# An expert's second layer: rounded weights and their rests side by side in one product of 512 columns

## The chip, the cores and the metric

The kernel runs on one core of one Trainium2 chip. The metric is the device time of one execution in microseconds (us), the median of several runs. A profile is one execution, recorded by the hardware profiler.

## The reference, cut to what matters

64 sequences of 128 tokens, 256 features each. First comes a gated cross attention, then a mixture of experts in which each of 8 experts picks its 1,024 best tokens of all 8,192. The change touches only the experts' second layer.

```python
scores = (x_flat @ Wg.T).T                      # 8 x 8192
top_vals, token_idx = jax.lax.top_k(scores, capacity)     # capacity 1024
token_w = jax.nn.softmax(top_vals, axis=-1)
xg = x_flat[token_idx]
h = jax.nn.silu(jnp.einsum('eic,ehc->eih', xg, W1)) * jnp.einsum('eic,ehc->eih', xg, W3)
y = jnp.einsum('eih,ech->eic', h, W2) * token_w[..., None]
out = jnp.zeros_like(x_flat).at[token_idx.reshape(-1)].add(y.reshape(-1, c))
x = x + jnp.tanh(g_ffn[0]) * out
```

## The kernel before, in words

`attention` computes the attention and leaves the rows of every token in DRAM. `choose_and_run` then finds the chosen tokens, and runs the 8 experts one after the other. There is no planner: each engine's queue is written out by hand, and the engines meet at semaphores.

TensorE multiplies in a rounded format (fp32r). So that no precision is lost, each operand is kept as two tensors, the rounded value (`hi`) and the rest that rounding left (`lo`), and a product is the sum of three: hi by hi, hi by lo, lo by hi.

One expert `e` on TensorE:

- `hidden(e, n)`, n = 0 to 7: the two first layers, 4 blocks of 128 hidden features for each half of 512 tokens. Each `products` call is 6 products of 512 columns (L1833). ScalarE takes the silu (L1499), VectorE multiplies (`gate`, L1698), ScalarE rounds (L1505) and VectorE makes the rest (`product_lo`, L1704).
- `down(e, st)`, st = 0 to 7: the second layer for a tile of 128 tokens. There are 12 products of 256 columns (L1874), for each of 4 blocks f of hidden features `hid_hi` by `w_hi`, `hid_hi` by `w_lo`, `hid_lo` by `w_hi`, all summed in the first 256 columns of the bank `y_ps[st % 2]`. Every product loads its own stationary operand of 128 columns. In a program's names a row reads `bank<-w_lo,hid_hi`.
- between the `down` tiles: transposes of the next expert's tokens after tiles 0, 2, 3 and 5 (L1821), and after tiles 0, 1 and 2 the small products `picks` for the expert after the next (L1810), where there is one.

Tile `st` may start when the bank that it shares with tile st - 2 has been emptied, that is, after `y_out` of tile st - 2. ScalarE empties it: `y_copy` (L1511) multiplies by the token's weight while it copies 256 columns to `y[st]`. GpSimd then adds `y[st]` to the output rows in DRAM by an indirect DMA (L1452), eight for an expert, one after the other.

ScalarE's queue behind the `down` tiles is: `y_copy` 0, `tokens_hi` (L1488, rounds the transposed tokens), `y_copy` 1, 2, `tokens_hi`, 3, `tokens_hi`, 4, `weigh` (L1494, the next expert's softmax: a table load and an exponential), `y_copy` 5, `tokens_hi`, 6, 7. VectorE's is: `product_lo` of the last block, `raw` (L1685), in experts 1 and 3 also `place_slots` (L1635, L1637), then three `positions` (L1646, each with a read of its accumulator), `tokens_lo` (L1677, the rest of the transposed tokens), three `positions`, `tokens_lo`, two `positions`, two `list_of` (L1655), `tokens_lo`, `tokens_lo`.

Of the kernel before, what the change touches and what calls it, by code (L numbers as in the profile page):

```python
# [27 lines left out]
F32R = mybir.dt.float32r  # L28
I32 = mybir.dt.int32
U32 = mybir.dt.uint32  # L30
ALU = mybir.AluOpType
# [3 lines left out]
P = 128  # L35
D = 256
# [4 lines left out]
KD = D // P  # L41
# [5 lines left out]
F = 512  # L47
# [87 lines left out]
def wait(eng, sem, value):  # L135

    if value > 0:
        eng.wait_ge(sem, value)
# [1122 lines left out]
def choose_and_run(nc, ctx, w, rows, scores_t, g_f, w1_t, w3_t, w2_t, out):  # L1261
# [3 lines left out]
    ST = CAP // P  # L1265
# [7 lines left out]
    FT = F // P  # L1273
# [3 lines left out]
    def sb(name, shape, dt=F32):  # L1277
        return ctx.enter_context(nc.sbuf_tensor(name, shape, dt))

    def sem(name):  # L1280
        return ctx.enter_context(nc.semaphore(name))
# [35 lines left out]
    raw_w = [[w1[p], w3[p], w2[p]] for p in range(2)]  # L1317
    x_hi = [sb(f"x_hi{p}", [P, KD, CAP], F32R) for p in range(2)]
    x_lo = [sb(f"x_lo{p}", [P, KD, CAP], F32R) for p in range(2)]
    w_hi = [[sb(f"w{i}_hi{p}", [P, KD, F], F32R) for i in (1, 3)] + [sb(f"w2_hi{p}", [P, FT, D], F32R)] for p in range(2)]  # L1320
    w_lo = [[sb(f"w{i}_lo{p}", [P, KD, F], F32R) for i in (1, 3)] + [sb(f"w2_lo{p}", [P, FT, D], F32R)] for p in range(2)]
    raw_s, e_s, sum_s, inv = sb("raw_s", [P, ST]), sb("e_s", [P, ST]), sb("sum_s", [P, 1]), sb("inv", [P, 1])
    weight = [sb(f"weight{p}", [P, ST]) for p in range(2)]
    act_h = [sb(f"act_h{i}", [P, SPAN]) for i in range(4)]
    hid_hi = [sb(f"hid_hi{i}", [P, FT, SPAN], F32R) for i in range(HT)]
    hid_lo = [sb(f"hid_lo{i}", [P, FT, SPAN], F32R) for i in range(HT)]
    y = [sb(f"y_{i}", [P, D]) for i in range(ST)]
# [3 lines left out]
    t_ps, h1_ps, y_ps, h3_ps = banks[1:3], banks[3:5], banks[5:7], [banks[7], banks[0]]  # L1331
# [4 lines left out]
    def pick_ps(n):  # L1336

        if n < ST + TT:
            return banks[3 + n % PICK_RING][:, 0:P + 1]
        i = n % ST if n >= 2 * ST else n - ST - TT  # L1340
        b = later_ps[i // 3] if n >= 2 * ST else y_ps[i // 3]
        return b[:, (i % 3) * (P + 1):(i % 3 + 1) * (P + 1)]
# [16 lines left out]
    s_raw, s_es, z_done, s_inv, s_wt = sem("s_raw"), sem("s_es"), sem("z_done"), sem("s_inv"), sem("s_wt")  # L1359
    h1_done, h3_done, silu_done, gate_done = sem("h1_done"), sem("h3_done"), sem("silu_done"), sem("gate_done")  # L1360
    hid_hi_done, hid_lo_done = sem("hid_hi_done"), sem("hid_lo_done")
    y_done, y_out = sem("y_done"), sem("y_out")
    s_add = [sem(f"s_add{i}") for i in range(ST)]

    def sync(sp):
# [26 lines left out]
    def gpsimd(pool):  # L1392
# [53 lines left out]
        def add(e):  # L1446
            for st in range(ST):
                wait(pool, s_add[st], 16 * e)
            pool.wait_ge(s_idx_add, e + 1)
            for st in range(ST):  # L1450
                pool.wait_ge(y_out, ST * e + st + 1)
                pool.indirect_dma_start(out[:, :], bass.IndirectOffsetOnAxis(ap=idx_add[e % 2][:, st:st + 1], axis=0),  # L1452
                                        y[st][:], None, compute_op=ALU.add).then_inc(s_add[st], 16)

# [86 lines left out]
    def vector(dve):  # L1541
# [97 lines left out]
        def positions(e, sts):  # L1639
            if e < E:  # L1640
                for st in sts:
                    n = ST * e + st
                    dve.wait_ge(s_pick, n + 1 if n < ST + TT else ST * e + sts[-1] + 1)
                    wait(dve, s_pos, n - 1)
                    g = pick_ps(n)
                    dve.tensor_scalar(cnt_junk[n % 2][:], g[:, 0:P], slot_of[:, st:st + 1], g[:, P:P + 1],  # L1646
                                      ALU.is_le, ALU.add, accum_out=pos[:, n:n + 1]).then_inc(s_pos, 1)

        def list_of(e, h):
            if e < E:  # L1650
                for i in range(HT):
                    wait(dve, s_xg[e % 2][i], 16 * TT * (e // 2))
                dve.wait_ge(s_pos, ST * e + (h + 1) * TT)
                cols = slice(h * TT, (h + 1) * TT)
                dve.tensor_copy(idx[e % 2][:, cols], pos[:, ST * e + h * TT:ST * e + (h + 1) * TT]).then_inc(s_idx, 1)  # L1655

        def list_to_add(e):
            for st in range(ST):
                wait(dve, s_add[st], 16 * (e - 1))
            dve.tensor_copy(idx_add[e % 2][:], pos[:, ST * e:ST * (e + 1)]).then_inc(s_idx_add, 1)  # L1660
# [10 lines left out]
        def tokens_lo(e, i):  # L1671
            if e < E:
                k, h = i % KD, i // KD
                dve.wait_ge(x_hi_done, TRANS * e + i + 1)
                wait(dve, h3_done, HID * (e - 1))
                cols = slice(h * SPAN, (h + 1) * SPAN)
                dve.tensor_tensor(x_lo[e % 2][:, k, cols], t_ps[i % 2][:, 0:SPAN], x_hi[e % 2][:, k, cols].bitcast(F32),  # L1677
                                  ALU.subtract).then_inc(t_out, 1)

        def raw(e):  # L1680
            if e < E:
                for h in range(HT):
                    dve.wait_ge(s_xg[e % 2][h], 16 * TT * (e // 2 + 1))
                wait(dve, s_es, e)
                dve.tensor_copy(raw_s[:].unsqueeze(2), xg[e % 2][:, :, D + e:D + e + 1]).then_inc(s_raw, 1)  # L1685

        def weights(e):
# [4 lines left out]
            wait(dve, y_out, ST * (e - 1))  # L1692
            dve.tensor_scalar(weight[e % 2][:], e_s[:], inv[:, 0:1], gf[:, 0:1], ALU.mult, ALU.mult).then_inc(s_wt, 1)

        def gate(e, n):
            dve.wait_ge(h3_done, HID * e + n + 1)
            dve.wait_ge(silu_done, HID * e + n + 1)
            dve.tensor_tensor(act_h[n % 4][:], act_h[n % 4][:], h3_ps[n % 2][:, 0:SPAN], ALU.mult).then_inc(gate_done, 1)  # L1698

        def product_lo(e, n):  # L1700
            dve.wait_ge(hid_hi_done, HID * e + n + 1)
            if n % FT == 0:
                wait(dve, y_done, ST * (e - 1) + (n // FT + 1) * TT)
            dve.tensor_tensor(hid_lo[n // FT][:, n % FT, :], act_h[n % 4][:], hid_hi[n // FT][:, n % FT, :].bitcast(F32),  # L1704
                              ALU.subtract).then_inc(hid_lo_done, 1)
# [18 lines left out]
        for e in range(E):  # L1724
            lag = 2 if e == 0 else 1
            a = PAIR_OF.get(e)
            for n in range(HID):
                if (e, n) == (0, 2):
                    tokens_lo(0, 2)
                    tokens_lo(0, 3)  # L1730
                    raw(0)
                gate(e, n)
                if a is not None and n == 5:
                    choose(a)
                if n > 0:
                    product_lo(e, n - 1)
                if e == 0 and n == 1:
                    positions(1, range(TT, TT + 3))
                if e == 0 and n == 2:
                    positions(1, range(TT + 3, ST))  # L1740
                    list_of(1, 1)
                if n == (3 if e == 0 else 1):
                    weights(e)
                if n == 3:
                    list_to_add(e)
                if a is not None and n == 1:
                    rank_tied(a)
                if n - lag in SPLIT_AT:
                    weights_lo(e + 1, SPLIT_AT[n - lag])
            product_lo(e, HID - 1)  # L1750
            raw(e + 1)
            if a is not None:
                place_slots(a)
            positions(e + 2, range(0, 3))
            tokens_lo(e + 1, 0)
            positions(e + 2, range(3, 6))
            tokens_lo(e + 1, 1)
            positions(e + 2, range(6, ST))
            for h in range(HT):
                list_of(e + 2, h)  # L1760
            tokens_lo(e + 1, 2)
            tokens_lo(e + 1, 3)

    def tensor(pe):

# [2 lines left out]
        for r in range(ROUNDS):  # L1768
            if r == 1:
# [9 lines left out]
                  start=True, stop=True).then_inc(s_th_ps, 1)  # L1779
# [43 lines left out]

        def total(e):
            pe.wait_ge(s_es, e + 1)
            wait(pe, y_out, ST * e)
            pe.matmul(z_ps, ones[:], sum_s[:], start=True, stop=True).then_inc(z_done, 1)

        def products(ps, e, i, f, h):
# [33 lines left out]
        def down(e, st):  # L1863
            h, t = st // TT, slice((st % TT) * P, (st % TT + 1) * P)
            pe.wait_ge(hid_lo_done, HID * e + (h + 1) * FT)
            pe.wait_ge(w_lo_done, 3 * e + 3)
            if e == 0 and st == 0:
                pe.wait_ge(s_pos, 2 * ST)
            if st == 1:
                pe.wait_ge(s_inv, e + 1)  # L1870
            wait(pe, y_out, ST * e + st - 1)
            passes_ = [(h_, w_, f) for f in range(FT) for h_, w_ in ((hid_hi, w_hi), (hid_hi, w_lo), (hid_lo, w_hi))]
            for n, (h_, w_, f) in enumerate(passes_):
                mm = pe.matmul(y_ps[st % 2][:, 0:D], h_[h][:, f, t], w_[e % 2][2][:, f, :], start=(n == 0), stop=(n == len(passes_) - 1))  # L1874
            mm.then_inc(y_done, 1)

        def busy(ps, n):
# [156 lines left out]
```

## Time and profile before

| | |
|---|---|
| median of 3 runs | 828.48 us (827.77 to 828.51) |
| the profiled execution, its own time | 828.76 us |
| its span in the trace | 827.0 us |
| outside the span | 1.76 us |
| TensorE busy | 757.6 us (92% of the span) |
| VectorE busy | 565.8 us (68%) |
| ScalarE busy | 513.6 us (62%) |
| GpSimd busy | 367.3 us (44%) |
| the experts, from the first `down` tile to the last | 548.7 to 813.7 us |

A busy time is the sum over an engine's instructions. Products overlap each other in the array, so the distance from one product's start to the next is what a product costs, and its own duration is longer than that.

### The profile page before, as it was taken

The page shows a single profiled execution, that of the slowest core. Times are in us where ns is not written, and L with a number is a line of the kernel's source. Part 1 is how long each engine was busy: PE and PEld are TensorE (multiplying, and loading weights), DVE is VectorE, ACT ScalarE, POOL GpSimd, SP SyncE. Part 2 cuts the span into 40 slices and gives each one's busy share as a digit, 9 for nine tenths or more (in the row PEclk, how much of TensorE's full clock was granted, in tenths as well). Part 3 has the DMA queues.
Part 4 walks back from the last instruction along what each step waited for, and adds up shares of the span by engine and source line. Part 5 has one row for each costly group of instructions (what it writes and reads, how often), then busy time and mean ns, then how long its engine had stood idle before and what let it go on. Part 6 is the DMA issues. An engine that isn't in the chain of part 4 may idle for free. (4 is left out here: it accounts for less than half of the span.)

```text
span 827.0 us, 24864 instructions
## 1 busy us (share of the span) xinstructions
PE 757.6 (92%) x9590; PEld 632.6 (76%) x9590; DVE 565.8 (68%) x1449; ACT 513.6 (62%) x1001; POOL 367.3 (44%) x761
## 2 busy tenths in 40 slices
PE   6899999999999999999998613899999999999993
PEld 3788888888888888888887401688989888888983
DVE  7477787778777887788768798574654847465340
ACT  4266777776777778777767674546555555655541
POOL 6133534453435434543412321447456384746605
PEclk9799999999999999999999855899999999999997
DMA  5443435543454445434332270435536364524404
GB/s 192 141 135 119 132 96 171 171 159 119 145 179 153 133 130 196 163 121 123 123 107 82 85 225 13 142 111 95 110 73 125 90 114 122 83 37 77 46 8 51
DMA packets 76772, 97.06 MB, mean 117 GB/s; under 512 B 8264, under 2 KB 55880, under 8 KB 76616
## 3 DMA queue, kind: packets, MB, share of 16 engines
q1 hardware_dynamic: 63120, 77.52, 28.7%
q0 software_dynamic: 12288, 17.05, 12.7%
q8 instruction: 77, 1.26, 0.6%
q10 hardware_dynamic: 1248, 0.92, 0.3%
q14 instruction: 39, 0.32, 0.1%
HBM read 52.37 MB, written 25.72 MB: 94 GB/s over the span
## 5 line engine op out<-in xcount | busy, mean ns | idle before, releaser
L746 DVE TENSOR_REDUCE m_sb<-a_ps 128x4 f32<-128x512 f32 x256 | 164.3, 684 | 53.6 <-PE a_ps L1047 52.0
L569 ACT ACTIVATE p_t<-b_ps 128x512 f32<-128x512 f32 x252 | 141.7, 589 | 66.1 <-PE b_ps L1055 63.7
L1047 PE MATMUL a_ps<-k_st,q_st 31*128 31x128 f32 x2048 | 150.7, 285 | 5.6 <-ACT p_t L569 2.2
L1047 PEld LDWEIGHTS a_ps<-k_st,q_st 31*128 31x128 f32 x2048 | 126.7, 188 | 31.1 <-issue 24.1
L1452 POOL DMA_INDIRECT out<-y,idx_add x64 | 100.3, 1567 | 110.7 <-ACT y L1511 88.9
L1055 PE MATMUL b_ps<-q_st,k_st 32*128 32x128 f32 x1984 | 143.8, 283 | 0.0
L482 POOL TENSOR_TENSOR x<-o_n,x_res 128x256 f32<-128x256 f32 x63 | 46.1, 732 | 187.7 <-DVE o_n L836 168.8
L1055 PEld LDWEIGHTS b_ps<-q_st,k_st 32*128 32x128 f32 x1984 | 120.2, 186 | 0.0
L1698 DVE TENSOR_TENSOR act_h<-act_h,bank 128x512 f32<-128x512 f32 x64 | 44.0, 688 | 84.2 <-PE bank L1833 81.5
L1833 PE MATMUL bank<-x_hi,w_hi 128*128 128x512 f32 x254 | 100.1, 394 | 0.0
L1833 PE MATMUL bank<-x_lo,w_hi 128*128 128x512 f32 x254 | 99.0, 390 | 0.0
L1833 PE MATMUL bank<-x_hi,w_lo 128*128 128x512 f32 x254 | 98.9, 389 | 0.0
L1443 POOL DMA_INDIRECT xg<-rows_scratch,idx x64 | 68.2, 1065 | 57.9 <-DVE idx L1655 39.0
L1499 ACT ACTIVATE act_h<-bank 128x512 f32<-128x512 f32 x64 | 38.3, 599 | 73.7 <-PE bank L1833 72.1
L1874 PE MATMUL bank<-w_hi,hid_hi 128*128 128x256 f32 x256 | 74.8, 292 | 0.0
L1874 PE MATMUL bank<-w_hi,hid_lo 128*128 128x256 f32 x256 | 71.4, 279 | 0.0
L1874 PE MATMUL bank<-w_lo,hid_hi 128*128 128x256 f32 x256 | 71.3, 278 | 0.0
L1075 PE MATMUL pv_ps<-p_t,v_aug 128*32 128x128 f32 x2016 | 68.1, 276 | 0.0
L1075 PEld LDWEIGHTS pv_ps<-p_t,v_aug 128*32 128x32 f32 x2016 | 51.2, 109 | 15.4 <-issue 12.8
L1511 ACT ACTIVATE y<-bank,weight 128x256 f32<-128x256 f32 x64 | 30.2, 472 | 46.8 <-PE bank L1874 46.5
L582 ACT ACTIVATE o_t<-pv_ps 128x512 f32<-128x512 f32 x63 | 37.6, 596 | 32.1 <-PE pv_ps L1075 32.1
L1833 PEld LDWEIGHTS bank<-x_hi,w_lo 128*128 128x128 f32 x254 | 47.7, 188 | 10.1
(294 smaller groups left out, 1734.3 us busy)
## 6 DMA issues: line engine op xcount, KB each, us to landing
w<-in_w_t SPq DMA_DIRECT2D x24, 512.0 KB, 5.0
rows_scratch<-xg SPq DMA_DIRECT2D x16, 528.0 KB, 4.0
x_in<-in_x SPq DMA_DIRECT2D x16, 512.0 KB, 4.7
c_t<-in_ctx_t SPq DMA_DIRECT2D x16, 512.0 KB, 4.6
k_st<-k_val SPq DMA_DIRECT2D x64, 128.0 KB
q_st<-q_val SPq DMA_DIRECT2D x64, 128.0 KB, 2.4
x_res<-in_x SPq DMA_DIRECT2D x16, 512.0 KB, 3.8
out<-x SPq DMA_DIRECT2D x16, 512.0 KB, 3.2
```

The costliest lines, as they stand in the source:

```text
L482: pool.tensor_tensor(x2[g.p][:, b.j, :], o_n[:], x_res[g.p][:, b.j, :], ALU.add).then_inc(x2_done, 1)
L569: act.activation(p_t[b.s % 2][:, 4 * r:4 * r + 4, :], ps[q % 2][:].rearrange("p (h s) -> p h s", s=P), ACT.Exp, scale=SCALE).then_inc(exp_ ...
L746: dve.tensor_reduce(m_sb[b.s % 2][:, 4 * q:4 * q + 4], a_ps[q % 2][:].rearrange("p (h s) -> p h s", s=P), AX_X, ALU.max).then_inc(max_done, 1)
L1047: mm = pe.matmul(a_ps[i][:, t * P:(t + 1) * P], q_st[p][r:r + A_K, t, tok], k_st[p][r:r + A_K, t, tok], start=True, stop=True)
L1055: mm = pe.matmul(b_ps[i][:, t * P:(t + 1) * P], k_st[p][r:r + B_K, t, tok], q_st[p][r:r + B_K, t, tok], start=True, stop=True)
L1075: mm = pe.matmul(ps[VW * i:VW * (i + 1), q * P:(q + 1) * P], v_aug[b.group.p][:, b.j, h, :], p_t[b.s % 2][:, h, :], start=True, stop=True)
L1443: pool.indirect_dma_start(xg[e % 2][:, st, :], None, rows[:, :], bass.IndirectOffsetOnAxis(ap=idx[e % 2][:, st:st + 1], axis=0)).then_inc( ...
L1452: pool.indirect_dma_start(out[:, :], bass.IndirectOffsetOnAxis(ap=idx_add[e % 2][:, st:st + 1], axis=0), y[st][:], None, compute_op=ALU.ad ...
L1499: act.activation(act_h[n % 4][:], h1_ps[n % 2][:, 0:SPAN], ACT.Silu).then_inc(silu_done, 1)
L1698: dve.tensor_tensor(act_h[n % 4][:], act_h[n % 4][:], h3_ps[n % 2][:, 0:SPAN], ALU.mult).then_inc(gate_done, 1)
L1833: mm = pe.matmul(ps[:, 0:SPAN], w_[e % 2][i][:, k, f], x_[e % 2][:, k, h * SPAN:(h + 1) * SPAN], start=(n == 0), stop=(n == len(passes_) - 1))
L1874: mm = pe.matmul(y_ps[st % 2][:, 0:D], h_[h][:, f, t], w_[e % 2][2][:, f, :], start=(n == 0), stop=(n == len(passes_) - 1))
```

## The change

`w2_hi` and `w2_lo` become the two halves of one tensor `w2_parts`, so that for each block f a single product of 512 columns computes `hid_hi` by `w_hi` (first half of the bank) and `hid_hi` by `w_lo` (second half). Four such products are followed by the four of `hid_lo` by `w_hi`, 256 columns wide, into the first half. ScalarE's copy of the first half stays. A new VectorE operation, `y_add`, multiplies the second half by the token's weight and adds it to `y[st]`. The bank is free for tile st + 2, and `y[st]` ready for GpSimd, when `y_add` has run (`y_sum`), no longer when `y_copy` has (`y_out`). `y_add` 0, 1 and 2 stand behind the `positions` of the same tile in VectorE's queue. `tokens_lo` of the second transposed block moves behind the last two `positions` and `y_add` 2.

```diff
@@ -1317,8 +1317,9 @@
     raw_w = [[w1[p], w3[p], w2[p]] for p in range(2)]
     x_hi = [sb(f"x_hi{p}", [P, KD, CAP], F32R) for p in range(2)]
     x_lo = [sb(f"x_lo{p}", [P, KD, CAP], F32R) for p in range(2)]
-    w_hi = [[sb(f"w{i}_hi{p}", [P, KD, F], F32R) for i in (1, 3)] + [sb(f"w2_hi{p}", [P, FT, D], F32R)] for p in range(2)]
-    w_lo = [[sb(f"w{i}_lo{p}", [P, KD, F], F32R) for i in (1, 3)] + [sb(f"w2_lo{p}", [P, FT, D], F32R)] for p in range(2)]
+    w2_parts = [sb(f"w2_parts{p}", [P, FT, 2, D], F32R) for p in range(2)]
+    w_hi = [[sb(f"w{i}_hi{p}", [P, KD, F], F32R) for i in (1, 3)] + [w2_parts[p][:, :, 0, :]] for p in range(2)]
+    w_lo = [[sb(f"w{i}_lo{p}", [P, KD, F], F32R) for i in (1, 3)] + [w2_parts[p][:, :, 1, :]] for p in range(2)]
     raw_s, e_s, sum_s, inv = sb("raw_s", [P, ST]), sb("e_s", [P, ST]), sb("sum_s", [P, 1]), sb("inv", [P, 1])
     weight = [sb(f"weight{p}", [P, ST]) for p in range(2)]
     act_h = [sb(f"act_h{i}", [P, SPAN]) for i in range(4)]
@@ -1359,7 +1360,7 @@
     s_raw, s_es, z_done, s_inv, s_wt = sem("s_raw"), sem("s_es"), sem("z_done"), sem("s_inv"), sem("s_wt")
     h1_done, h3_done, silu_done, gate_done = sem("h1_done"), sem("h3_done"), sem("silu_done"), sem("gate_done")
     hid_hi_done, hid_lo_done = sem("hid_hi_done"), sem("hid_lo_done")
-    y_done, y_out = sem("y_done"), sem("y_out")
+    y_done, y_out, y_sum = sem("y_done"), sem("y_out"), sem("y_sum")
     s_add = [sem(f"s_add{i}") for i in range(ST)]
     def sync(sp):
@@ -1448,7 +1449,7 @@
                 wait(pool, s_add[st], 16 * e)
             pool.wait_ge(s_idx_add, e + 1)
             for st in range(ST):
-                pool.wait_ge(y_out, ST * e + st + 1)
+                pool.wait_ge(y_sum, ST * e + st + 1)
                 pool.indirect_dma_start(out[:, :], bass.IndirectOffsetOnAxis(ap=idx_add[e % 2][:, st:st + 1], axis=0),
                                         y[st][:], None, compute_op=ALU.add).then_inc(s_add[st], 16)
@@ -1691,6 +1692,10 @@
             dve.wait_ge(s_gf, 1)
             wait(dve, y_out, ST * (e - 1))
             dve.tensor_scalar(weight[e % 2][:], e_s[:], inv[:, 0:1], gf[:, 0:1], ALU.mult, ALU.mult).then_inc(s_wt, 1)
+
+        def y_add(e, st):
+            dve.wait_ge(y_out, ST * e + st + 1)
+            dve.scalar_tensor_tensor(y[st][:], y_ps[st % 2][:, D:2 * D], weight[e % 2][:, st:st + 1], y[st][:], ALU.mult, ALU.add).then_inc(y_sum, 1)
         def gate(e, n):
             dve.wait_ge(h3_done, HID * e + n + 1)
@@ -1752,14 +1757,22 @@
             if a is not None:
                 place_slots(a)
             positions(e + 2, range(0, 3))
+            y_add(e, 0)
             tokens_lo(e + 1, 0)
             positions(e + 2, range(3, 6))
+            y_add(e, 1)
+            positions(e + 2, range(6, ST))
+            y_add(e, 2)
             tokens_lo(e + 1, 1)
-            positions(e + 2, range(6, ST))
             for h in range(HT):
                 list_of(e + 2, h)
+            y_add(e, 3)
             tokens_lo(e + 1, 2)
+            y_add(e, 4)
+            y_add(e, 5)
             tokens_lo(e + 1, 3)
+            for st in range(6, ST):
+                y_add(e, st)
     def tensor(pe):
@@ -1823,7 +1836,7 @@
         def total(e):
             pe.wait_ge(s_es, e + 1)
-            wait(pe, y_out, ST * e)
+            wait(pe, y_sum, ST * e)
             pe.matmul(z_ps, ones[:], sum_s[:], start=True, stop=True).then_inc(z_done, 1)
         def products(ps, e, i, f, h):
@@ -1868,10 +1881,11 @@
                 pe.wait_ge(s_pos, 2 * ST)
             if st == 1:
                 pe.wait_ge(s_inv, e + 1)
-            wait(pe, y_out, ST * e + st - 1)
-            passes_ = [(h_, w_, f) for f in range(FT) for h_, w_ in ((hid_hi, w_hi), (hid_hi, w_lo), (hid_lo, w_hi))]
-            for n, (h_, w_, f) in enumerate(passes_):
-                mm = pe.matmul(y_ps[st % 2][:, 0:D], h_[h][:, f, t], w_[e % 2][2][:, f, :], start=(n == 0), stop=(n == len(passes_) - 1))
+            wait(pe, y_sum, ST * e + st - 1)
+            for f in range(FT):
+                pe.matmul(y_ps[st % 2][:], hid_hi[h][:, f, t], w2_parts[e % 2][:, f, :, :].rearrange("p i d -> p (i d)"), start=(f == 0), stop=False)
+            for f in range(FT):
+                mm = pe.matmul(y_ps[st % 2][:, 0:D], hid_lo[h][:, f, t], w_hi[e % 2][2][:, f, :], start=False, stop=(f == FT - 1))
             mm.then_inc(y_done, 1)
         def busy(ps, n):
```

## Rows read from the trace of the kernel before

**Rows 1.** Busy time of each engine in two stretches of the experts.

```profile
core 0: us, PE busy (x) PEld busy (x) DVE busy (x) ACT busy (x) POOL busy (x), PEclk, DMA share, GB/s
580.00:620.00 40.00, 40.00 (x238) 34.63 (x238) 23.46 (x54) 22.57 (x38) 21.10 (x16) 1.00 0.45 94
740.00:780.00 40.00, 40.00 (x256) 36.23 (x255) 18.50 (x29) 24.56 (x43) 24.31 (x19) 1.00 0.40 61
```

**Rows 2.** Chain of work that ended last: start, duration, engine and line, count.

```profile
593.50 0.44 PE bank L1821 x4
593.94 2.83 PE bank L1874 x24
596.77 0.44 PE bank L1821 x4
597.21 2.73 PE bank L1874 x24
599.93 5.46 PE bank L1833 x24
...
808.40 0.48 ACT y L1511
```

**Rows 3.** The second layer's line on TensorE: duration min/median/max in ns, first and last start.

```profile
L1874 PE MATMUL bank<-w_hi,hid_hi x256: 276/279/392, 548.7 to 813.5; 128*128 128x256 f32 x128
```

**Rows 4.** Timeline, a wide product behind a narrow one: start, duration.

```profile
605.24 0.28 PE L1827 MATMUL bank<-sum_s,ones 128*128 128x1 f32 x2
605.38 0.48 PE L1833 MATMUL bank<-x_hi,w_hi 128*128 128x512 f32 x1
605.69 0.40 PE L1833 MATMUL bank<-x_lo,w_hi 128*128 128x512 f32 x1
```

**Rows 5.** Groups of VectorE instructions before the experts, by shape: count | busy us, mean ns.

```profile
L836 DVE TENSOR_TENSOR o_n<-o_ps,rden_g 128x256 f32<-128x256 f32 x63 | 26.7, 425 | 2.3
L723 DVE SCALAR_TENSOR_TENSOR k_val<-f_ps,bk_sb,mask_b 128x512 f32<-128x512 f32 x30 | 22.4, 746 | 2.9 <-PE f_ps L1018 2.9
L788 DVE SCALAR_TENSOR_TENSOR sc<-xg,turn,sc 128x384 f32<-128x384 f32 x3 | 1.8, 610 | 0.0
L788 DVE SCALAR_TENSOR_TENSOR sc<-xg,turn,sc 128x128 f32<-128x128 f32 x3 | 1.0, 346 | 0.1
```

**Rows 6.** Timeline of expert 1, tiles 4 to 7, ScalarE, TensorE and VectorE.

```profile
595.39 0.47 ACT L1511 ACTIVATE y<-bank,weight 128x256 f32<-128x256 f32 x1 [0.82 <-PE bank L1874]
595.89 1.28 ACT L1494 ACT_TABLE_LOAD   x1
...
597.48 0.45 ACT L1511 ACTIVATE y<-bank,weight 128x256 f32<-128x256 f32 x1
...
598.30 0.19 PEld L1874 LDWEIGHTS bank<-w_hi,hid_hi 128*128 128x128 f32 x1
598.41 0.28 PE L1874 MATMUL bank<-w_hi,hid_hi 128*128 128x256 f32 x1
```

**Rows 7.** Timeline of expert 1: VectorE starts on ScalarE's result.

```profile
591.71 0.60 ACT L1488 ACTIVATE x_hi<-bank 128x512 fp32r<-128x512 f32 x1
592.34 0.69 DVE L1677 TENSOR_TENSOR x_lo<-bank,x_hi 128x512 fp32r<-128x512 f32 x1 [1.49 <-ACT x_hi L1488]
```

**Rows 8.** Timeline of expert 0: TensorE starts on VectorE's result.

```profile
537.32 0.09 DVE L1646 DVE_READ_ACCUMULATOR cnt_junk<-bank,slot_of 128x1 f32 x1
537.46 0.30 PEld L1827 LDWEIGHTS bank<-sum_s,ones 128*128 128x128 f32 x2 [1.51 <-DVE cnt_junk L1646]
```

**Rows 9.** Timeline, VectorE behind three positions and TensorE's third tile, experts 0 to 3.

```profile
552.80 0.39 PE L1874 MATMUL bank<-w_hi,hid_hi 128*128 128x256 f32 x1
552.92 0.69 DVE L1677 TENSOR_TENSOR x_lo<-bank,x_hi 128x512 fp32r<-128x512 f32 x1
...
589.15 0.69 DVE L1677 TENSOR_TENSOR x_lo<-bank,x_hi 128x512 fp32r<-128x512 f32 x1
589.54 0.39 PE L1874 MATMUL bank<-w_hi,hid_hi 128*128 128x256 f32 x1
...
625.14 0.69 DVE L1677 TENSOR_TENSOR x_lo<-bank,x_hi 128x512 fp32r<-128x512 f32 x1
625.90 0.39 PE L1874 MATMUL bank<-w_hi,hid_hi 128*128 128x256 f32 x1
...
662.18 0.69 DVE L1677 TENSOR_TENSOR x_lo<-bank,x_hi 128x512 fp32r<-128x512 f32 x1
662.61 0.39 PE L1874 MATMUL bank<-w_hi,hid_hi 128*128 128x256 f32 x1
```

**Rows 10.** Timeline of the last expert, ScalarE, VectorE and GpSimd.

```profile
803.35 1.48 DVE L1704 TENSOR_TENSOR hid_lo<-act_h,hid_hi 128x512 fp32r<-128x512 f32 x2
...
804.16 0.48 ACT L1511 ACTIVATE y<-bank,weight 128x256 f32<-128x256 f32 x1
...
805.43 1.55 POOL L1452 DMA_INDIRECT out<-y,idx_add  x1 [20.20 <-ACT y L1511]
807.28 1.55 POOL L1452 DMA_INDIRECT out<-y,idx_add  x1 [0.30 <-issue]
...
818.43 1.55 POOL L1452 DMA_INDIRECT out<-y,idx_add  x1 [0.30 <-issue]
```

## The prediction

> **What bounds the kernel now.** I read the busy times by stretch first, then the chain of work that ended last, then the timelines around the second layer. In two stretches of 40 us that lie wholly in the experts TensorE is busy for 40.00 us at the full granted clock (1.00, the 2.4 GHz level), while VectorE has 18.5 to 23.5 us of work [rows 1]. In the chain every piece of the experts' part is TensorE, product behind product, until 808.40, where ScalarE's copy takes over [rows 2]; no TensorE wait stands in that part. So what TensorE issues there is paid one to one, up to the last expert. In the last expert GpSimd takes over: its eight indirect DMAs start every 1.86 us, from 805.43 to 818.43 (13.00 / 7), and a tile of TensorE takes only 1.41 us there, so the end is set by when the first of them may start [rows 10]. Of the 64 tiles 57 lie on the path: seven experts and the first tile of the eighth.
>
> **What TensorE saves.** The columns stay the same: 12 x 256 = 3,072 before, 4 x 512 + 4 x 256 = 3,072 after. The question is whether eight products and loads are cheaper than twelve. The chain shows 24 wide products in 5.46 us, 227.5 ns each, and 24 narrow ones in 2.73 us, 113.8 ns, exactly half [rows 2]. At that rate a product has no price besides its columns, and nothing is saved. But the 24 before them took 2.83 us, 117.9 ns each [rows 2]. The narrow products have two rates. Going through the starts of the 768 products of this line (256 of each kind, 548.7 to 813.7) [rows 3], 48 tiles run at 117.9 ns (call them dear) and 16 at 113.8 ns (cheap); 41 of the dear are on the path. I take the dear rate to come from the load of the next stationary operand, which a narrow product barely covers and a wide one covers twice over. So a tile costs 12 x 117.9 = 1.415 us (dear) or 1.365 us (cheap) before; after it costs 4 x 227.5 + 4 x 113.8 = 1.365 us, or 1.382 us where the four narrow ones are still dear. A dear tile gains 0.033 to 0.050 us, a cheap one loses 0 to 0.017 us.
>
> Not every tile can hand that on. Where a later start is set by another engine's chain (next part), what TensorE saved in the two tiles before it is waited away: tiles 5 and 6 of seven experts, and tiles 0 and 1 of experts 0, 1 and 3. That leaves 37 tiles, 28 dear and 9 cheap. The gain is 28 x 0.033 - 9 x 0.017 = 0.77 us with dear narrow products, 28 x 0.050 = 1.40 us with cheap ones; nothing, if the loads are not the reason. I take 0.8 us, since three tiles in four are dear today.
>
> The first product behind a small one is followed late: 0.31 us from start to start for a wide one, against 0.227 us otherwise [rows 4]. Its excess of 0.08 us is there at 512 columns, so a wide product does not hide it. I count nothing for it.
>
> The Trainium skill, "TensorE: Matmul & The Clock Gate", section "Back-to-back issue gap", gives a stream of loads and products some 131 ns for a product of 512 columns. By that figure a wide product would cost less than two narrow ones, and this change would be a clear gain (a rival below). The trace does not agree: 227.5 ns [rows 2].
>
> **What VectorE pays.** 64 `y_add`, 128 x 256, one operand in PSUM. No instruction of this kind and size is in the trace. Below it stands a tensor by tensor product of 128 x 256 out of PSUM, 425 ns. The same kind of instruction took 610 ns for 384 columns and 346 ns for 128, which puts 256 at 478 ns; its 746 ns for 512 columns out of PSUM, less 256 columns of 1.03 ns, give 482 ns [rows 5]. I take 0.48 us, with 0.42 us as the lower bound. In all that is 31 us, some 4 us an expert; VectorE is busy for 23.5 us of 40 [rows 1], so the work itself lies beside TensorE's and costs nothing. Without that cover it would be the whole 31 us. What costs is the order: `y_add` is now the last link before a bank is free.
>
> The links are short: VectorE starts 0.03 us after ScalarE ends (592.31 to 592.34) [rows 7], and TensorE's load starts 0.05 us after VectorE ends (537.41 to 537.46) [rows 8]. So a bank comes free 0.03 + 0.48 + 0.05 = 0.56 us after `y_copy`'s end, if VectorE is idle.
>
> **Where that is too late.**
>
> Tile 7 waits for `y_add` 5. ScalarE's table load and exponential stand between `y_copy` 4 and 5, so in expert 1 `y_copy` 5 ends at 597.93. `y_add` 5 ends at 598.44, and the load of tile 7 may start at 598.49; it started at 598.30 [rows 6]. That is 0.19 us. The same sequence stands in experts 0 to 6: 7 x 0.19 = 1.33 us. Behind the waiting load stand tiles 7 and the next expert's `hidden`, that is, the path.
>
> Tile 2 waits for `y_add` 0, which stands behind three `positions`. Its place in the queue is where `tokens_lo` starts now. Adding 0.48 + 0.05 to that start and taking away when tile 2 started gives, by expert [rows 9]: 0: 552.92 + 0.53 - 552.80 = 0.65 us; 1: 589.68 - 589.54 = 0.14 us; 3: 662.71 - 662.61 = 0.10 us; 2: 625.67 against 625.90, a margin of 0.23 us. Experts 4 and 5 look like 2 (their rows repeat the pattern), 6 has no `positions`. Sum 0.89 us. Expert 0 is the worst since its last weights' rests are made one block later.
>
> Elsewhere I find room. Tiles 3 to 6 each have transposes or picks between them and the tile whose bank they take, 0.44 us and more [rows 2]. `tokens_lo`, moved behind `y_add` 2, is not needed before the transposes after tile 5. The gathers behind GpSimd's eight adds shift with them, and are not needed for another expert's length. `y_add` 7 stands before the next `gate`, which waits for twelve wide products, 2.7 us.
>
> The end: in the last expert VectorE still makes `hid_lo` until 804.83. Its two instructions of 0.69 us follow each other at 0.61 us elsewhere, so `y_add` 0 can start near 804.75 and ends at 805.23, where `y_copy` 0 ended at 804.64 [rows 10]. GpSimd's row of eight starts 0.59 us later, and so does the end.
>
> **Sum.** 1.33 + 0.89 + 0.59 - 0.8 = +2.0 us. On the profiled execution's own time of 828.76 us (span 827.0 plus 1.76 around it) that is 830.8; the median of the runs is 0.28 us lower, so 830.5 us.
>
> **Rivals.**
>
> *Waits dearer, no gain.* A load that waits for a semaphore finds TensorE's queue empty, and each of the ten late starts pays the excess behind a small product as well, 0.08 us [rows 4]: +0.8 us, and the dear rate stays (gain 0). 2.81 + 0.8 = +3.6 us, 832.1 us. For it: the dear rate is not explained by any row. Against: a wait that ends 0.2 us late leaves products in the array.
>
> *Waits nearly hidden.* `y_add` takes 0.42 us, which takes 0.06 us off each of the 11 places (0.7 us), and the narrow products are cheap (gain 1.4 us): 2.81 - 0.66 - 1.4 = +0.75 us, 829.2 us. The same, for a measurement.
>
> *Faster: the wide product in front hides what follows a small one.* Four or five times an expert `down` starts behind transposes or picks, and the load for its second product is late by about 0.1 us, which 256 columns can't cover. If 512 can, 7 x 5 x 0.1 = 3.5 us are saved, and with the 0.8 us they beat the waits: 2.81 - 4.3 = -1.5 us, and with cheap narrow products -2.1 us, 826.4 us. It decides where over half of the excess goes. Against it: the wide products of the first layer show the excess too [rows 4].
>
> *Faster by far: a wide product costs much less than two narrow ones.* It would have to fall below 2 x 113.8 ns; at 0.13 us, 57 x 4 x 0.1 = 23 us would be gained, 806 us. The 24 products of 227.5 ns [rows 2] are the same instruction in the same format, so this has next to no chance. The page named above is where the figure comes from.
>
> *VectorE becomes the bound.* It would need 40 us of work in 40; it has 23.5 and gets some 4 more [rows 1]. Only the order can hurt.
>
> **How the numbers follow.** The forecast (a net loss of 1 to 3 us) 0.45; dearer waits 0.21; nearly hidden 0.19; the excess hidden 0.12; cheap wide products 0.03. A measurement of this kernel can tell about 0.2% (1.66 us) from no change, so slower begins at 830.14 us and faster ends at 826.82 us. The forecast lies across the first bound; I give two thirds of it to slower. Slower: 0.30 + 0.21 = 0.51. Same: 0.15 + 0.19 = 0.34. Faster: 0.15. The range goes from half-way into the faster rival, 827.2, to a little above the dearer waits, 832.7 us; the likeliest case's own is 829.5 to 831.5 us.
>
> **What the profile after would show.** (1) The wide products of the second layer start 0.227 us apart, the narrow ones 0.114 or 0.118. (2) TensorE's idle time shows waits for VectorE's new line: about 0.19 us before tile 7 in seven experts, 0.65 us before tile 2 of expert 0, little before tile 2 of experts 1 and 3. (3) `y_add` takes 0.42 to 0.48 us. (4) GpSimd's first add of the last expert starts 0.6 us later against TensorE's last products. The prediction is wrong if TensorE shows no wait and the starts behind transposes close up (then faster), or if `y_add` takes 0.6 us or more, for then tiles 2 and 3 wait in every expert.

## The result

| | before | after |
|---|---|---|
| median of 6 runs each | 827.58 us (826.83 to 828.51) | 831.46 us (830.93 to 833.21) |
| ratio | | 1.0046, 95% interval 1.0036 to 1.0056 |
| the profiled execution, its own time | 828.76 us | 831.42 us |
| its span | 827.0 us | 829.7 us |
| TensorE / VectorE busy | 757.6 / 565.8 us | 756.9 / 593.1 us |

The change costs 0.46% (3.0 to 4.6 us). To see where, I use one stretch that every run has: from the second layer's first product in expert 0 to GpSimd's first indirect add in expert 7. Before, it is 548.69 to 805.43, 256.74 us. After, it is 548.08 to 808.05, 259.97 us: 3.23 us longer. (The attention part happened to end 0.6 us earlier in the profile after, which is why the spans differ by 2.7 us only.)

The groups of the changed line, page and line view after, which answer to [rows 3] and [rows 5] (out<-in, count | busy us, mean ns | idle before):

```profile
L1886 PE MATMUL bank<-w_parts,hid_hi 128*128 128x512 f32 x256 | 73.7, 410 | 1.4 <-DVE y L1698 1.1
...
L1698 DVE SCALAR_TENSOR_TENSOR y<-bank,weight,y x64: 476/483/486, 552.3 to 816.6; 128x256 f32<-128x256 f32 x64
```

TensorE's own rows name only three waits, 1.1 us. The rows of its weight loads tell the rest, in the view of waits (engine and line, waited for, us in total, times, longest):

```profile
PEld bank L1886 <- issue: 3.0, 10, 0.9
PEld bank L1823 <- issue: 2.0, 12, 0.2
```

Ten times a load of the second layer came late. Before, its line (L1874) has no such row. (The second row, loads behind the small products, is there before too.) A TensorE row overlaps its neighbours, which covers a short stall; the load's row does not. Seven of the ten are tile 7. Here is the chain after for expert 2, where tile 7 begins at 635.62:

```profile
633.75 0.44 PE bank L1834 x4
634.19 0.93 PE bank L1886 x4
635.12 0.45 PE bank L1888 x4
635.58 0.04 issue
635.62 1.17 PE bank L1886 x4
636.78 0.46 PE bank L1888 x4
```

The wait shows as 0.04 us of idle time there (pieces of the chain run from end to end, so the 0.93 and 1.17 us of tiles 6 and 7 are not two prices of the same thing). The same place in expert 1, timeline after, against [rows 6]:

```profile
597.96 0.46 ACT L1512 ACTIVATE y<-bank,weight 128x256 f32<-128x256 f32 x1
...
598.45 0.48 DVE L1698 SCALAR_TENSOR_TENSOR y<-bank,weight,y 128x256 f32<-128x256 f32 x1 [1.58 <-ACT y L1512]
...
599.04 0.53 PEld L1886 LDWEIGHTS bank<-w_parts,hid_hi 128*128 128x128 f32 x3 [0.21 <-issue]
```

`y_copy` 5, `y_add` 5, load of tile 7: the chain is the forecast one, and the last link is 0.11 us (598.93 to 599.04). The first product of tile 7 follows its late load by 0.03 us. The other three are tile 2 of experts 0, 1 and 3. Expert 0, timeline after, against [rows 9]:

```profile
552.31 0.48 DVE L1698 SCALAR_TENSOR_TENSOR y<-bank,weight,y 128x256 f32<-128x256 f32 x1
...
552.90 0.53 PEld L1886 LDWEIGHTS bank<-w_parts,hid_hi 128*128 128x128 f32 x3 [0.89 <-issue]
552.93 0.71 PE L1886 MATMUL bank<-w_parts,hid_hi 128*128 128x512 f32 x2 [0.74 <-DVE y L1698]
```

And the end, against [rows 10]:

```profile
805.39 1.48 DVE L1709 TENSOR_TENSOR hid_lo<-act_h,hid_hi 128x512 fp32r<-128x512 f32 x2
...
806.17 0.47 ACT L1512 ACTIVATE y<-bank,weight 128x256 f32<-128x256 f32 x1
806.78 0.48 DVE L1698 SCALAR_TENSOR_TENSOR y<-bank,weight,y 128x256 f32<-128x256 f32 x1
808.05 1.55 POOL L1453 DMA_INDIRECT out<-y,idx_add  x1 [20.43 <-DVE y L1698]
```

`y_copy` 0 ends at 806.64, `y_add` 0 at 807.26, 0.62 us later. GpSimd starts 0.79 us after that, as it started 0.79 us after `y_copy` 0 before.

### The profile page after: what moved, and what is told of

The parts are those of the page before. It is cut to its first block and busy times, and to the rows that moved or that the text cites. A ratio compares the mean times of both kernels' runs of the same rounds, so it can differ in the third digit from the quotient of the medians.

```text
span 829.7 us, 24416 instructions
## 1 busy us (share of the span) xinstructions
PE 756.9 (91%) x9334; PEld 620.1 (75%) x9334; DVE 593.1 (71%) x1513; ACT 513.8 (62%) x1001; POOL 370.1 (45%) x761
## 5 line engine op out<-in xcount | busy, mean ns | idle before, releaser
L1444 POOL DMA_INDIRECT xg<-rows_scratch,idx x64 | 70.1, 1095 | 58.1 <-DVE idx L1656 39.2
L1886 PE MATMUL bank<-w_parts,hid_hi 128*128 128x512 f32 x256 | 73.7, 410 | 1.4 <-DVE y L1698 1.1
L1846 PEld LDWEIGHTS bank<-x_hi,w_hi 128*128 128x128 f32 x254 | 47.9, 188 | 9.5
L1846 PEld LDWEIGHTS bank<-x_lo,w_hi 128*128 128x128 f32 x254 | 47.9, 188 | 9.3
```

The lines of the kernel that those rows point to most:

```text
L1444: pool.indirect_dma_start(xg[e % 2][:, st, :], None, rows[:, :], bass.IndirectOffsetOnAxis(ap=idx[e % 2][:, st:st + 1], axis=0)).then_inc( ...
L1846: mm = pe.matmul(ps[:, 0:SPAN], w_[e % 2][i][:, k, f], x_[e % 2][:, k, h * SPAN:(h + 1) * SPAN], start=(n == 0), stop=(n == len(passes_) - 1))
L1886: pe.matmul(y_ps[st % 2][:], hid_hi[h][:, f, t], w2_parts[e % 2][:, f, :, :].rearrange("p i d -> p (i d)"), start=(f == 0), stop=False)
```

## The experiments

Eight kernels were run. Each is compared with the kernel before on the same chip. "Stretch" is the one above; "late loads" is the count in the loads' row of the second layer's first product. A pitch is the distance between two tiles' first products. Times against before are medians of many executions; stretch, late loads and pitches come from one profiled execution of each kernel. The kernel before and "narrow, new order" agree in their stretch to 0.01 us.

| run | time against before, 95% interval | stretch, us | late loads |
|---|---|---|---|
| before | 1 | 256.74 | 0 |
| after | 1.0046 (1.0036 to 1.0056) | 259.97 | 10 |
| weigh later | 1.0025 (1.0014 to 1.0035) | 258.22 | 3 |
| `y_add` 0 first | 1.0041 (1.0029 to 1.0053) | 259.34 | 8 |
| both | 1.0007 (0.9999 to 1.0016) | 257.57 | 1 |
| wide, no `y_add` | 1.0000 (0.9992 to 1.0009) | 256.46 | 0 |
| narrow, with `y_add` | 1.0038 (1.0026 to 1.0051) | 260.45 | 10 |
| narrow, new order | 0.9991 (0.9982 to 1.0001) | 256.74 | 0 |
| repaired | 1.0001 (0.9990 to 1.0011) | 256.49 | 0 |
| repaired, alternating | 1.0010 (1.0000 to 1.0021) | 256.90 | 0 |

My theory going in: the loss is the ten late loads and the end, and TensorE's own gain is small. Its rivals were that a wait taken away only uncovers the next one, and that TensorE saves nothing or much more.

### Taking the waits away

```diff
-                if st == 4:
+                if st == 5:
                     weigh(e + 1)
```

> The changed kernel, with ScalarE's weigh (table load and exponential) moved from behind y_copy 4 to behind y_copy 5 and the last tokens_hi. From the second layer's first product of expert 0 to GpSimd's first add of expert 7 the kernel before took 256.74 us, the changed one 259.97. Theory (tile 7 waits for y_add 5, and that late start also pays the 0.09 us excess): the pitch from tile 6 to 7 falls from 1.67 to 1.39 us in seven experts, this stretch to 258.0 us, the time to some 0.23% over the kernel before. Rival (the later tiles or the next expert's first layer wait for ScalarE instead): pitch falls, stretch stays near 260, ratio 1.0045.

The pitch from tile 6 to 7 became 1.47 us in all seven experts. The expected 1.39 forgot the late start behind the transposes of tile 6, so the 1.67 held 0.20 us of wait. The stretch fell by 1.75 us, 0.25 us for each expert, to 258.22. ScalarE's later softmax held nothing up. The rival falls. The rest of the 0.25 us is in the products behind the late start. Tile 7 of expert 1 in the timeline of the changed kernel:

```profile
599.08 1.17 PE L1886 MATMUL bank<-w_parts,hid_hi 128*128 128x512 f32 x4
600.08 0.62 PE L1888 MATMUL bank<-w_parts,hid_lo 128*128 128x256 f32 x4
```

and in this run's:

```profile
598.20 1.08 PE L1886 MATMUL bank<-w_parts,hid_hi 128*128 128x512 f32 x4
599.11 0.63 PE L1888 MATMUL bank<-w_parts,hid_lo 128*128 128x256 f32 x4
```

From the first wide product to the first narrow one it is 1.00 us behind the wait and 0.91 us without it. Of these 0.09 us the first layer of the next expert gives back 0.03 us.

```diff
-            positions(e + 2, range(0, 3))
             y_add(e, 0)
+            positions(e + 2, range(0, 3))
```

> The changed kernel, with y_add 0 ahead of the three positions in VectorE's queue. Theory (tile 2 waits for y_add 0 behind positions): the pitch from tile 1 to 2, 2.66, 2.10 and 2.10 us in experts 0, 1 and 3, becomes 1.87 everywhere; the stretch falls by 1.25 us to 258.7, ratio about 1.003. Rival (positions, pushed back by 0.4 us, hold the transposes or tile 3): pitch 1 to 2 falls, pitch 2 to 3 or 3 to 4 grows by as much, ratio 1.0045.

The pitch from tile 1 to 2 became 1.85 to 1.86 us in experts 0, 1 and 3, as the theory had it. But in expert 0 the pitch from 2 to 3 grew from 2.21 to 2.81 us. The stretch fell by only 0.63 us. In experts 1 and 3 the theory holds, in expert 0 the rival: `y_add` 1, behind the second three `positions`, is late next. The expected 258.7 us and 1.003 were missed (259.34 and 1.0041). The chain of this run shows it:

```profile
554.72 0.19 issue
554.91 0.15 DVE cnt_junk L1647 x2
555.05 0.19 issue
555.24 0.09 DVE cnt_junk L1647
555.33 0.41 DVE y L1698
555.74 0.14 issue
555.87 1.16 PE bank L1886 x4
```

In the changed kernel tile 2's wait had covered this one.

> Both moves. Theory (these ten late starts are the loss, with the 0.58 us at the end): the stretch falls by 3.3 us to 256.7, the kernel before's, ratio 1.000. Rival (each wait removed uncovers the next one, tile 3 or 6): the stretch stays above 258, ratio above 1.002.

The two gains add up: 257.57 us, one late load. Neither forecast was met: the stretch is 0.9 us above the theory's, and below the rival's 258 us, although what the rival describes does happen at tile 3 of expert 0. The load's row:

```profile
PEld bank L1886 <- issue: 0.6, 1, 0.6
```

Over the wide kernel without `y_add` (256.46 us, below) 1.1 us are left. They are that load, 0.56 us (pitch 2.81 us in expert 0, against 2.25 us without `y_add`), and the end, 0.6 us.

The last of the series has both moves too. It also moves `y_add` 1 ahead of its `positions`, and does expert 7 as before (twelve narrow products, no `y_add`):

```diff
+            y_add(e, 1)
             positions(e + 2, range(3, 6))
-            y_add(e, 1)
...
         def y_add(e, st):
+            if e == E - 1:
+                return
...
-                pool.wait_ge(y_sum, ST * e + st + 1)
+                pool.wait_ge(y_sum if e < E - 1 else y_out, ST * e + st + 1)
...
-            wait(pe, y_sum, ST * e + st - 1)
+            wait(pe, y_out if e == E - 1 and st > 1 else y_sum, ST * e + st - 1)
```

> The changed kernel with all of its waits taken away: weigh behind y_copy 5, y_add 0 ahead of the first positions, y_add 1 ahead of the second three, and the last expert done in the old form (twelve narrow products, no y_add). Theory (tile 7, tile 2, then tile 3 of expert 0, and the end are the whole cost of y_add, 3.5 us): the stretch becomes that of the run without y_add, 256.5 us, ratio 0.999 to 1.000. Rival (a wait is left or a new one comes): above 257.2 us.

256.49 us and no late load. `y_add` is still there 56 times, 27 us of VectorE's time, and costs nothing. The time is that of the kernel before (1.0001). Even a repaired change brings nothing that can be measured.

### What TensorE gains by itself

```diff
         def y_add(e, st):
-            dve.wait_ge(y_out, ST * e + st + 1)
-            dve.scalar_tensor_tensor(y[st][:], y_ps[st % 2][:, D:2 * D], weight[e % 2][:, st:st + 1], y[st][:], ALU.mult, ALU.add).then_inc(y_sum, 1)
+            pass
```

with every wait on `y_sum` turned back into one on `y_out`.

> The changed kernel without y_add: the product of the hidden values with the weights' rests is computed and left out of the result, and bank and y are released by y_copy as before. What TensorE alone gains. Theory (narrow products are dear at 117.9 ns in three tiles of four because their loads are barely covered, and only four narrow ones are left in a tile): 57 tiles on the path gain 1.1 to 2.0 us, the stretch is 254.7 to 255.6 us, ratio 0.998 to 0.9985. Rival (price goes by columns alone): 256.7 us, ratio 1.000. Rival (the excess behind small products hides under 512 columns): 253 us or less, ratio 0.9955.

The stretch is 256.46 us, a gain of 0.28 us where I expected 1.1 to 2.0. That is nearly the rival of columns alone. The mechanism can be seen, though. In the last expert, where no small product comes between, TensorE's timeline has:

```profile
801.27 1.08 PE L1885 MATMUL bank<-w_parts,hid_hi 128*128 128x512 f32 x4
802.18 0.64 PE L1887 MATMUL bank<-w_parts,hid_lo 128*128 128x256 f32 x4
802.66 1.09 PE L1885 MATMUL bank<-w_parts,hid_hi 128*128 128x512 f32 x4
803.58 0.63 PE L1887 MATMUL bank<-w_parts,hid_lo 128*128 128x256 f32 x4
804.05 1.09 PE L1885 MATMUL bank<-w_parts,hid_hi 128*128 128x512 f32 x4
```

From start to start four wide ones take 0.91 to 0.92 us and four narrow ones 0.47 to 0.48, a tile 1.39 us against the 1.41 before. But five of an expert's eight tiles (six in experts 1 and 3, four in expert 6) start behind transposes or small products. There four wide products take 1.01 to 1.05 us, 0.10 to 0.13 more than in a row. The kernel before pays nearly as much in the same places: the second narrow product starts 0.20 to 0.23 us behind the first and not 0.11 to 0.12, so it is 0.08 to 0.11 us late. In tile 2 of expert 0 before, the product behind the first one (552.80 in [rows 9]) is:

```profile
553.03 0.28 PE L1874 MATMUL bank<-w_lo,hid_hi 128*128 128x256 f32 x1
```

and the tile in this run:

```profile
551.71 1.20 PE L1885 MATMUL bank<-w_parts,hid_hi 128*128 128x512 f32 x4
552.75 0.50 PE L1887 MATMUL bank<-w_parts,hid_lo 128*128 128x256 f32 x3
```

Summed over the starts in the two traces, the 57 tiles themselves are 0.59 us shorter. The next expert's first layer, whose products did not change, is 0.31 us longer behind them (0.04 to 0.05 us in each of seven experts: the starts of its first eleven products are some 0.23 to 0.24 us apart). The net is the 0.28 us. A tile gains 0.03 us at best, and where the narrow products had been cheap already it loses 0.02 to 0.03 us (pitch 1.47 us against 1.45 for tile 6 in expert 0).

```diff
-            passes_ = [(h_, w_, f) for f in range(FT) for h_, w_ in ((hid_hi, w_hi), (hid_hi, w_lo), (hid_lo, w_hi))]
+            passes_ = [(h_, w_, f) for f in range(FT) for h_, w_ in ((hid_hi, w_hi), (hid_hi, w_lo))]
+            passes_ += [(hid_lo, w_hi, f) for f in range(FT)]
```

> The kernel before with only the order of its twelve narrow products changed to that of the changed kernel: the eight with hid_hi first, then the four with hid_lo. Theory (the small gain in the run without y_add comes from the width): the pitch of the last expert's tiles stays 1.41 us, ratio 1.000. Rival (it came from the order): pitch 1.39 us.

The order alone gives nothing: the pitch stays 1.41 us and the stretch 256.74. The chain of this run has the two prices of [rows 2] again, and the dear one in the whole last expert, 11.32 / 96 = 117.9 ns:

```profile
594.93 2.83 PE bank L1875 x24
597.76 0.44 PE bank L1821 x4
598.20 2.73 PE bank L1875 x24
...
803.70 11.32 PE bank L1875 x96
```

For the cause of the dear price I had named the load behind a narrow product. If so, wide and narrow in turn should cure it:

```diff
             for f in range(FT):
                 pe.matmul(y_ps[st % 2][:], hid_hi[h][:, f, t], w2_parts[e % 2][:, f, :, :].rearrange("p i d -> p (i d)"), start=(f == 0), stop=False)
-            for f in range(FT):
                 mm = pe.matmul(y_ps[st % 2][:, 0:D], hid_lo[h][:, f, t], w_hi[e % 2][2][:, f, :], start=False, stop=(f == FT - 1))
```

> The same, with wide and narrow products alternating (block f wide, block f narrow) in place of four wide and then four narrow. Theory (a narrow product is dear only when it has to cover the load of the product behind another narrow one): a tile's eight products take 1.365 us in place of 1.385, the stretch is some 1 us shorter, 255.5 us, ratio 0.9985. Rival (what is dear about a tile is not the neighbours of the narrow products): the stretch stays 256.5 us; or, if every load behind a narrow product is late, it is longer than that.

It did the opposite. The stretch is 256.90 us, 0.4 us longer than with four and four. The chain of this run shows wide ones at up to 0.24 us and narrow ones at 0.12 us:

```profile
561.32 0.24 PE bank L1889
561.56 0.12 PE bank L1890
561.68 0.24 PE bank L1889
...
562.38 0.24 PE bank L1889
```

A pair takes 0.35 to 0.36 us (561.32 to 562.38 is three pairs in 1.06), so a tile 1.41 us, the dear price of twelve narrow ones. My explanation of the dear price does not stand as I gave it: a narrow product with a wide one on either side is dear too, and makes the wide one dear. Wide behind wide in the first layer is cheap, 0.2275 us. The 57 tiles took 0.77 us longer than with four and four, and the next experts' first layers 0.33 us less, as in the kernel before; so the stretch shows only part of what alternating costs. What sets the price is left open; no run here tells a load that ends late from an array that takes it late.

### What y_add costs by itself

The twelve narrow products of before, with `y_add` reading the bank's first half:

```diff
-            dve.scalar_tensor_tensor(y[st][:], y_ps[st % 2][:, D:2 * D], ...
+            dve.scalar_tensor_tensor(y[st][:], y_ps[st % 2][:, 0:D], ...
```

> The changed kernel with the second layer's twelve narrow products of before, all into the bank's first half, and y_add reading that first half (so it adds the weighted tile a second time; the output is about doubled there). y_add alone, without the wide product. Its stretch (first product of the second layer to GpSimd's first add of expert 7) against 256.74 us before. Theory (the loss is y_add's place in the order and has nothing to do with the width): 256.74 + 3.5 = 260.2 us, ratio 1.0045. Rival (narrow tiles last longer, so the waits shrink): 259 us or less, ratio 1.003.

260.45 us, 3.71 us over the kernel before, ten late loads again:

```profile
PEld bank L1887 <- issue: 2.7, 10, 0.8
```

With the wide product, `y_add` costs 259.97 - 256.46 = 3.51 us. So the two parts are nearly independent: `y_add` costs 3.5 to 3.7 us, and the width gains 0.28 us without `y_add` and 0.48 us with it (260.45 - 259.97). The rival (259 us or less) falls.

## Why the prediction came out as it did

The direction and the places were right: 830.5 us forecast, 831.46 measured, slower. That the two times lie so close is partly luck. The forecast was built on a median before of 828.48 us, and with six runs it is 827.58. Of the change itself the sum was +2.0 us; the stretch shows +3.23 and the medians +3.9, both above the 1 to 3 us of the likeliest case, and nearer to the +3.6 us of the rival "waits dearer, no gain". Term by term:

| term | forecast | measured | from |
|---|---|---|---|
| tile 7 waits for `y_add` 5, seven times | +1.33 | +1.75 | weigh later |
| tile 2 waits for `y_add` 0, experts 0, 1, 3 | +0.89 | +1.29 | pitches 2.66, 2.11, 2.10, against 1.86 each |
| the end | +0.59 | +0.6 | `y_add` 0 ends 0.62 us behind `y_copy` 0 |
| all of `y_add` | +2.81 | +3.51 | after, less wide without `y_add` |
| TensorE's gain | -0.8 | -0.28 | wide without `y_add` |
| sum | +2.0 | +3.23 | the stretch |

The three measured terms add up to 3.6 rather than 3.51 us, since tile 3 follows a late tile 2 some 0.03 us more closely.

**The late starts were mis-sized, by 0.7 us.** Three things went into it. First, the link from VectorE to the load: I took 0.05 us from [rows 8], and behind `y_add` it is 0.11 us in all ten places (552.79 to 552.90, 589.97 to 590.08, 598.93 to 599.04). The one row that I had took its start from the end of an accumulator read, which need not be what the semaphore waited for. Second, at tile 2 I set the load's start against the start of a product, and the product follows its late load by another 0.03 us. These two make most of what tile 2 lost beyond the forecast (0.1 us in each of three places). At tile 7 they do not show: its first product follows the late load by 0.03 us, where it follows a punctual one by 0.11 us, and that takes the longer link back. Counted from tile 4's last product, it is 0.14 to 0.20 us later than in the kernel before, with 0.19 us forecast. Third, the rival "waits dearer" named an excess of 0.08 us behind each late start. At tile 7 it is there, in the four wide products behind the wait (1.00 us against 0.91), less the 0.03 us that the first layer gives back; I had counted nothing. At tile 2 it adds nothing, since that tile starts behind small products anyway (1.01 us against 1.04 without the wait).

**The gain was mis-sized.** 0.8 us was forecast for 37 tiles, and 0.28 us is what 57 tiles gave without any wait. Two steps failed. The first is the cost of a tile after, 1.365 to 1.382 us with the excess behind small products taken as alike at both widths. Four wide products in a row do run within 0.005 us of four times 227.5 ns, and the last four narrow ones are dear in 32 of the 57 tiles. But in the 36 of the 57 tiles that start behind small products, four wide ones take on average 0.12 us over that, where four narrow ones took 0.10 us over their own price. That is 0.02 us each, 0.7 us in all. That a wide product does not hide the excess was right; that nothing need be counted for it was not. The second is that nothing behind a tile changes: the next expert's first layer lost 0.31 us. The reason given for the dear price, loads that a wide product covers, was not borne out either: alternating should have made every product cheap, and it made most of them dear.

**What held.** `y_add` takes 483 ns (0.48 taken). VectorE was busy for 23.46 us of 40 before [rows 1] and is for 26.27 after, which hides the work itself; the repaired kernel shows it outright. Experts 2, 4 and 5 had a margin at tile 2, though 0.13 to 0.14 us and not 0.23, which fits the longer link and the 0.03 us behind the load. "Elsewhere I find room" held in the changed kernel, but for tile 3 of expert 0 only because tile 2 waited first; that the next `y_add` is late behind it, and by how much (0.56 us), the forecast did not say. The faster rivals fell: 512 columns did not hide what follows a small product, and a wide product costs 0.23 us, not 0.13.

The repaired kernel ties with the kernel before and doesn't beat it, and neither does any other here, so the kernel before remains the best.

## What to carry to other kernels

Count columns before loads: fewer, wider products with the same columns saved 0.28 us in 57 tiles. Measure the products behind a changed group too; here they gave up half of what the group had gained, though nothing in them had changed. When an operation is added between a result and the release of its bank, its duration matters less than what stands ahead of it in its engine's queue and in the queue of the engine that feeds it; here 56 of 64 such operations cost nothing once three places in two queues were reordered, and the last expert was left as it was. Look for short TensorE stalls in the rows of the weight loads: the products' own rows showed 3 of the 10.

## What the runs showed of the hardware

A stream of products in this format has two prices for the same columns: 113.8 or 117.9 ns for 256 columns, in whole pieces of 24 or 96 products, with the same sequence of twelve in every tile and a granted clock of 1.00 over the stretch. Alternating 512 and 256 columns runs at the dear price (1.41 us for a tile's 3,072 columns, where no small product comes before it), four and four in between (1.39). In the kernel before, tiles 6 and 7 are the cheap ones in experts 0, 1, 3 and 4, and others in experts 2 and 6. What decides it is not explained.

A stream also carries something over: the first layer's unchanged products took 0.04 to 0.05 us longer per expert when the second layer in front of them was four wide and four narrow.

Behind small products (transposes and picks) the next product of the second layer is followed 0.08 to 0.11 us late at 256 columns and 0.09 to 0.12 us late at 512.

The time from the end of a VectorE operation on PSUM to the start of a weight load that waits for it was 0.11 us in all ten places of the changed kernel. The first product followed such a late load by 0.03 us, and a punctual one at tile 7 by 0.11 us.
